# Three tiles of expert 0 between the last aggregation and the row scatters of the last batches

**Profile.** One profiled execution on the slowest core, in us unless ns is written; L12 is line 12 of the kernel. 1 busy time (PEld: TensorE's weight loads), 2 busy tenths in 40 slices (PEclk: granted clock), 3 DMA queues, 4 the chain that ended last, 5 costly groups with the idle time before them and its releaser, 6 DMA issues.

```text
span 462.1 us, 12320 instructions
## 1 busy us (share of the span) xinstructions
PE 433.1 (94%) x3484; PEld 417.6 (90%) x3485; DVE 325.0 (70%) x821; ACT 250.7 (54%) x607; POOL 322.1 (70%) x358
## 2 busy tenths in 40 slices
PE   9899989999999999859999999999999999999991
PEld 5699989999999999749999989999999999899990
DVE  4859879988888887642687767757667778476550
ACT  5844334454454443012776667666666667566660
POOL 3275588888888888663577777777757776677662
PEclk9999989999999999978999999999999999999996
DMA  7952444434454411122645435234353343122110
GB/s 240 366 184 91 139 137 139 138 138 146 170 171 168 150 60 47 59 86 80 185 130 167 151 108 194 80 121 138 92 169 89 110 134 103 51 84 68 44 45 1
DMA packets 40204, 57.48 MB, mean 124 GB/s; under 512 B 4718, under 2 KB 28910, under 8 KB 40176
## 3 DMA queue, kind: packets, MB, share of 16 engines
q1 hardware_dynamic: 28464, 33.90, 23.4%
q0 software_dynamic: 6624, 16.92, 10.1%
q10 hardware_dynamic: 5088, 6.30, 4.2%
HBM read 38.07 MB, written 20.35 MB: 126 GB/s over the span
## 4 chain that ended last, share of the span: by engine, by line
PE 32%; POOL 27%; issue 14%; DMA 13%; DVE 5%; POOLq 5%; SPq 2%; ACT 1%; DVEq 0%; ACTq 0%
PE ao_ps L502 11%; DMA rt<-expert_rows 10%; POOL res L1119 9%; PE pi_ps L481 9%; PE pj_ps L481 8%; POOL out L1099 6%; POOL hl_ L1114 4%; POOL tok_early L1124 4%; POOL expert_rows L1067 2%; DVE y L992 2%; PE ao_ps L498 2%; POOLq L1111 1%; DMA xt<-x_t 1%; PE zt_ps L403 1%; POOLq L1119 1%
## 5 line engine op out<-in xcount | busy, mean ns | idle before, releaser
L1099 POOL DMA_INDIRECT out<-y,tok x72 | 75.6, 1050 | 62.5 <-DVE y L992 50.6
L1067 POOL DMA_INDIRECT expert_rows<-x,slot_i x64 | 69.8, 1091 | 24.3 <-issue 20.9
L731 ACT ACTIVATE hr<-pj_ps,b_t 128x256 f32<-128x256 f32 x72 | 34.3, 476 | 71.7 <-PE pj_ps L583 68.2
L633 ACT ACTIVATE mj_h<-pj_ps,rs 128x264 fp32r<-128x264 f32 x64 | 30.8, 483 | 72.4 <-PE pj_ps L481 66.4
L982 DVE TENSOR_TENSOR hl_<-hr,hh 128x256 fp32r<-128x256 f32 x108 | 46.1, 427 | 28.0 <-ACT hh L734 24.9
L502 PE MATMUL ao_ps<-mj_l,adj_h 128*128 128x264 f32 x256 | 65.2, 285 | 0.0
L502 PE MATMUL ao_ps<-mj_h,adj_h 128*128 128x264 f32 x256 | 65.2, 285 | 0.0
L1059 POOL TENSOR_TENSOR x<-xin,mi 128x528 f32<-128x528 f32 x32 | 44.8, 1400 | 10.2 <-ACT xin L644 10.0
L502 PEld LDWEIGHTS ao_ps<-mj_h,adj_h 128*128 128x128 f32 x256 | 48.4, 189 | 0.0
L502 PEld LDWEIGHTS ao_ps<-mj_l,adj_h 128*128 128x128 f32 x256 | 48.3, 189 | 0.0
L598 PE MATMUL ao_ps<-ew_h,hh 128*128 128x256 f32 x152 | 45.6, 300 | 1.7 <-POOL hl_ L1114 1.2
(11 more groups left out here) (184 smaller groups left out, 1422.0 us busy)
## 6 DMA issues: line engine op xcount, KB each, us to landing
rt<-expert_rows SPq DMA_DIRECT2D x38, 260.0 KB
xt<-x_t SPq DMA_DIRECT2D x16, 512.0 KB, 4.8
xin<-x SPq DMA_DIRECT2D x16, 512.0 KB, 3.6
stage<-L_ffn_W ACTq DMA_DIRECT2D x12, 512.0 KB, 4.3
expert_rows<-filling SPq DMA_DIRECT2D x8, 260.0 KB, 3.3
stage<-L_ffn_W SPq DMA_DIRECT2D x4, 512.0 KB, 7.1
out<-y,tok POOLq DMA_INDIRECT x72
stage<-adj_t SPq DMA_DIRECT2D x2, 512.0 KB, 7.8
```

What stands on the lines that cost most here:

```text
L633: act.activation(mj_h[b % 2][:, t, :], pj_ps[t % 2][:, 0:GX], ACT.Identity, scale=rs1[b % 2][:, t:t + 1]).then_inc(s_mjh, 1)
L731: act.activation(hr[:, c, :], h_ps[c], ACT.Relu, bias=b1_t[:, bass.ds(e * KH + c, 1)]).then_inc(s_hr, 1)
L1067: pool.indirect_dma_start(out=rows, out_offset=bass.IndirectOffsetOnAxis(ap=slot_i[b % 2][:, t:t + 1].bitcast(U32), axis=0), in_=x1[b % X1 ...
L1099: pool.indirect_dma_start(out=out_rows, out_offset=bass.IndirectOffsetOnAxis(ap=tokens.bitcast(U32), axis=0), in_=values, in_offset=None, ...
```

**Starting point.**

| what | value |
|---|---|
| time, median of 3 runs | 463.42 us (462.21 to 464.21) |
| time of the profiled execution | 463.86 us |
| span in the profile | 462.1 us |
| TensorE (PE) busy | 433.1 us, 94% |
| VectorE (DVE) busy | 325.0 us, 70% |
| ScalarE (ACT) busy | 250.7 us, 54% |
| GpSimd (POOL) busy | 322.1 us, 70% |
| chain that ended last, by engine | PE 32%, POOL 27%, issue 14%, DMA 13% |
| span from 194.5 to 217.0 us | PE 16.77 of 22.50 us busy, POOL 11.82, DVE 7.76, ACT 3.29; mean granted clock 0.77 |

**Task.**

```python
# first layer: x is (16, 512, 256), adj is (512, 512)
xn = _layernorm(x)
mi, mj = xn @ Wi.T, xn @ Wj.T
deg = adj.sum(axis=1)
x = x + deg[None, :, None] * (mi + b) + einsum('ij,bjo->bio', adj, mj)
# second layer: 8 experts, 256 -> 512 -> 256
xf = _layernorm(x).reshape(8192, 256)
idx = argmax(xf @ Wg + bg, axis=-1)
for e in range(8):
    h = relu(xf @ W1[e] + b1[e])
    y = h @ W2[e] + b2[e]
    out = where((idx == e)[:, None], y, out)
x = x + out
```

**Patch.** The first three tiles of expert 0 (`EARLY = 3`) are run outside the loop, behind the last aggregation. Whether such a tile is complete is read from the number of tokens seen before batch B-3's ranks (tile 0) and before batch B-2's ranks (tiles 1 and 2), by `count_done`; a tile that is not complete reads a block of filling at the end of the table (`EMPTY`) instead of its rows, and the loop then runs it as before. The loop over expert 0 begins behind the complete ones (`table_i[:, 3]`), and its tile count is made smaller by them. The splitting of the weights of expert 0 moves into the last steps of the first stage, that of expert 1 to the early tiles, and the load of expert 2 to SyncE. In the early tiles VectorE does what GpSimd does for a tile in the loop (the low part of the last hidden chunk, the residual and the token numbers), and GpSimd issues the output scatters (`store_tile`) behind the last row scatters. The matmuls on constants of this stretch are gone. The number of tiles in an expert is now total // 256 + 1.

```diff
-    CAP = T + TILE
+    EARLY = 3
+    CAP = T + 2 * TILE
+    EMPTY = E * CAP - TILE
+            sp.wait_ge(s_const, CONSTS)
+            sp.dma_start(rows[EMPTY:EMPTY + TILE, :].rearrange("(t p) n -> p t n", p=P), filling[:]).then_inc(s_fill, 16)
...
-            sp.wait_ge(s_table, 1)
-            sp.wait_ge(s_const, CONSTS)
-            fill_behind(0)
-            sp.wait_ge(s_table, TABLE)
             sp.sem_inc(s_rt, 16)
+            sp.wait_ge(s_sc[0], scattered(B - 4))
+            sp.wait_ge(s_sc[1], scattered(B - 5))
+            sp.wait_ge(s_early_row, 1)
+            sp.wait_ge(s_fill, 16)
+            load_tile(0, early_row(0))
+            sp.wait_ge(s_sc[1], scattered(B - 3))
+            sp.wait_ge(s_early_row, EARLY)
+            for g in range(1, EARLY):
+                load_tile(g, early_row(g))
+            sp.wait_ge(s_ewl, QUARTERS)
+            load_expert(sp, 2, 0)
+            sp.wait_ge(s_table, 1)
+            fill_behind(0)
...
-                    sp.wait_ge(s_fill, 16 * (e + 1))
+                    sp.wait_ge(s_fill, 16 * (e + 2))
                         sp.wait_ge(s_sc[parity], 16 * NT * B // 2)
+                    first_row = sp.value_load(table_i[0:1, 3, bass.ds(e, 1)], min_val=0, max_val=(E - 1) * CAP + EARLY * TILE)
                     with sp.Fori(0, tiles) as n:
-                        g = base + n
-                        load_tile(g, e * CAP + n * TILE)
+                        load_tile(EARLY + base + n, sp.snap((first_row + n * TILE).with_bounds(min_val=0, max_val=E * CAP - TILE)))
...
+                if b == B - 2:
+                    pe.wait_ge(s_early, 1)
+                if b == B - 1:
+                    pe.wait_ge(s_early, 3)
+                if B - 3 <= b < B - 1:
+                    pe.matmul(so_far_ps, ones_b[:], seen[q][:], start=True, stop=True)
                 r = rank_ps.rearrange("p (t e) -> p t e", t=NT)
...
+                for s in range(1, B + 1):
                     for t in range(NT):
                         if s < B:
                             proj_j(s, t)
                             proj_i(s, t)
-                        if t == 2 and 2 <= s < B:
+                        if t == 2 and 2 <= s < B or t == NT - 1 and s == B:
                             ranks(s - 2)
                         if s <= B:
                             agg(s - 1, t, parts)
-                    if s >= B:
-                        keep_busy(16, idle_ps)
-                        ranks(s - 2)
...
-            pe.wait_ge(s_seen, 2 * B)
-            pe.wait_ge(s_slot, 2 * B)
-            pe.matmul(total_ps, ones_b[:], seen[B % 2][:], start=True, stop=True).then_inc(s_total, 1)
-            pe.wait_ge(s_table, TABLE)
+                transpose_rows(0)
+                pe.wait_ge(s_xg, NT * B)
+                pe.wait_ge(s_mjl, NT * B)
+                pe.wait_ge(s_ewl, QUARTERS)
+                first_layer(0, 0)
+                ranks(B - 1)
+                pe.wait_ge(s_x1, NT * B)
+                second_layer(0, 0, range(KH - 1))
+                transpose_rows(1)
+                second_layer(0, 0, range(KH - 1, KH))
+                pe.wait_ge(s_seen, 2 * B)
+                pe.wait_ge(s_slot, 2 * B)
+                pe.matmul(total_ps, ones_b[:], seen[B % 2][:], start=True, stop=True).then_inc(s_total, 1)
+                first_layer(1, 0)
+                transpose_rows(2)
+                second_layer(1, 0)
+                first_layer(2, 0)
+                second_layer(2, 0)
...
-            keep_busy(68)
-            transpose_rows(0)
...
+            pe.wait_ge(s_table, TABLE)
+            transpose_rows(EARLY)
...
                     hold(pe)
                     with pe.Fori(0, tiles) as n:
-                        ffn(base + n, e, i)
+                        ffn(EARLY + base + n, e, i)
...
+                if B - 6 <= s < B - 2:
+                    split_quarter(0, 0, s - (B - 6), None)
...
             for k in range(QUARTERS):
-                split_quarter(0, 0, k, None)
+                split_quarter(1, 1, k, None)
             normalise(0)
             copy_transposed(0)
             normalise(1)
+            hidden(0, 0)
+            copy_transposed(1)
+            normalise(2)
+            hidden(1, 0)
+            copy_transposed(2)
+            hidden(2, 0)
+            normalise(3)
+            copy_transposed(3)
+            normalise(4)
+            act.wait_ge(s_table, TABLE)
...
+                dve.wait_ge(s_hh, (KH - HALF_H) * (g + 1))
+                dve.tensor_tensor(hl_[:, KH - 1, :], hr[:, KH - 1, :], hh[:, KH - 1, :].bitcast(F32),
+                                  ALU.subtract).then_inc(s_hl3, 1)
+            def residual(g):
+                dve.wait_ge(s_rt, 16 * (g + 2))
+                dve.wait_ge(s_y, TH * (g + 1))
+                dve.tensor_tensor(res[:], rt[:, g % RING, :, 0:D], b2_sb[:, 0:D].unsqueeze(1).to_broadcast([P, TH, D]),
+                                  ALU.add).then_inc(s_free, 1)
+                dve.wait_ge(s_tok, g + 1)
+                dve.tensor_copy(tok_early[:].unsqueeze(2), rt[:, g % RING, :, D:D + 1].bitcast(I32)).then_inc(s_free, 1)
+            def take_early(g, done):
+                dve.tensor_scalar(early_row_i[:, g:g + 1], done[:, 0:1], float(g * TILE - EMPTY), float(EMPTY), ALU.mult, ALU.add).then_inc(s_early_row, 1)
+            def count_done(b):
+                dve.wait_ge(s_rank, b + 1)
+                if b == B - 3:
+                    dve.scalar_tensor_tensor(done_first[:], so_far_ps, float(TILE), first_expert[:], ALU.is_ge, ALU.mult).then_inc(s_early, 1)
+                    dve.wait_ge(s_early, 1)
+                    take_early(0, done_first[:])
+                else:
+                    dve.wait_ge(s_early, 1)
+                    for k in range(EARLY - 1):
+                        dve.scalar_tensor_tensor(done_more[:, k, :], so_far_ps, float((k + 2) * TILE), done_first[:], ALU.is_ge, ALU.mult).then_inc(s_early, 1)
+                    dve.wait_ge(s_early, EARLY)
+                    for k in range(EARLY - 1):
+                        take_early(k + 1, done_more[:, k, :])
+            def make_table():
+                dve.wait_ge(s_early, EARLY)
+                dve.tensor_tensor(done_early[:], done_more[:, 0, :], done_more[:, 1, :], ALU.add).then_inc(s_early, 1)
+                dve.wait_ge(s_early, EARLY + 1)
+                dve.tensor_tensor(done_early[:], done_early[:], done_first[:], ALU.add).then_inc(s_early, 1)
+                dve.wait_ge(s_total, 1)
+                dve.tensor_tensor(table_i[:, 0, :], total_ps, region[:, 0, :], ALU.add).then_inc(s_table, 1)
...
+                dve.scalar_tensor_tensor(table_i[:, 3, :], done_early[:], float(TILE), region[:, 0, :], ALU.mult, ALU.add).then_inc(s_table, 1)
+                dve.wait_ge(s_table, 4)
+                dve.scalar_tensor_tensor(table_f[:, 0, :], table_i[:, 2, :], 1.0, done_early[:], ALU.add, ALU.subtract).then_inc(s_base, 1)
...
+            dve.sem_inc(s_y, TH)
+            add_x1(B - 1, 0)
+            choose(B - 2)
+            count_chosen(B - 2)
+            shift2(B - 2)
+            add_x1(B - 1, 1)
+            statistics2(B - 1, 0)
+            add_x1(B - 1, 2)
+            count_done(B - 2)
+            find_slots(B - 2)
+            add_x1(B - 1, 3)
+            statistics2(B - 1, 1)
+            variance2(B - 1)
+            low_transposed(0)
+            choose(B - 1)
+            count_chosen(B - 1)
+            shift2(B - 1)
+            hidden_parts(0, range(HALF_H))
+            find_slots(B - 1)
+            hidden_parts(0, range(HALF_H, KH))
+            last_hidden_low(0)
+            low_transposed(1)
+            dve.wait_ge(s_b2, 32)
+            residual(0)
+            finish_tile(0)
+            make_table()
+            hidden_parts(1, range(KH))
+            last_hidden_low(1)
+            low_transposed(2)
+            residual(1)
+            dve.wait_ge(s_pi, NT * B)
+            split_quarter(1, 1, 0)
+            finish_tile(1)
+            hidden_parts(2, range(KH))
+            last_hidden_low(2)
+            residual(2)
+            split_quarter(1, 1, 1)
+            finish_tile(2)
+            for k in range(HALF_H, QUARTERS):
+                split_quarter(1, 1, k)
+            low_transposed(3)
...
+            pool.sem_inc(s_free, 2 * RING)
+            pool.sem_inc(s_tok, 1)
+            for t in range(TH):
+                scatter_out(filling[:, t, 0:D], filling[:, t, D:D + 1])
...
             scatter_rows(B - 3, range(HALF, NT))
+            scatter_rows(B - 2, range(1))
             scale2(B - 1)
-            scatter_rows(B - 2)
+            scatter_rows(B - 2, range(1, NT))
             scatter_rows(B - 1)
+            def store_tile(g):
+                for t in range(TH):
+                    pool.wait_ge(s_y, TH * (g + 1) + t + 1)
+                    hold(pool)
+                    scatter_out(y[:, t, :], tok[:, t:t + 1])
+            for g in range(EARLY):
```

(176 more changed lines are left out.)

78 lines of the change are left out of this document (32 added, 46 removed).

**Forecast.** Where the change acts, a chain of waits, not TensorE, was taken as the bound. 463.4 us, less 19.4 for three tiles, plus 3.5 for the later loop start, gave 447.5 us, range 443.5 to 454.0.

**Outcome.** Faster: a run takes 3.2% less time than it did.

The kernel after takes 447.82 us (median of 4 runs, 447.27 to 449.81); the kernel before takes 462.81 us (median of 4, 462.01 to 464.21). The ratio is 0.9675, 95% interval 0.9642 to 0.9708: 15.0 us less. The forecast was 447.5 us.

The account below looks back on a forecast made before the run.

Parts of the forecast that it names:

- The gap without expert work: Between the last aggregation matmul (194.27 us) and the first expert tile's transposes (217.00): 22.5 us without expert work, bound by waits.
- A tile of the loop is worth 6.45 us: In the expert loop, by GpSimd's output scatters, a tile takes 6.45 us; three tiles leaving the loop save 19.4 us.
- The three tiles are complete: Expert 0 has about 915 tokens; the third tile needs 768, in proportion there are 800: likely complete, the first two certainly.
- the loop starts 2 to 5 us later: At the loop's start, after the last row scatter and table: shared engines delay it 2 to 5 us, taken as 3.5.
- output scatters delay the next tile's output: In the gap, a tile's output scatters queue behind the row scatters on GpSimd and delay the next tile's output; no separate size.
- The work added in the first stage and at the start falls into idle time: In the aggregation stage and at the program's start, added work falls into idle time; no term in the sum.
- the term of +3.5 us: At the loop's start: the estimated delay of 2 to 5 us, entered in the sum as 3.5 us.
- the late first tile that the forecast counted: In the loop, a late first tile of expert 1, included in the 3.5 us taken for the later start.

**Why the prediction was right, and where two of its steps were wrong.**

The main cause of the outcome is the one that was forecast: three tiles of expert 0 run while TensorE would otherwise multiply constants, and the loop is three tiles shorter. With the early tiles left running on filling and none of them taken, the changed kernel took 467.8 us; with two taken 454.5; with three 447.8. That is 6.6 us for a tile and 20.0 us for three. But the time came out at the forecast value also because two steps missed in opposite directions, and that part is luck.

- The gap without expert work, 22.5 us bound by a chain of waits and not by TensorE: right. With TensorE's branch removed from the kernel before, and with it 4 us of its idle time, TensorE was through with its matmuls on constants 4.74 us before the first tile and waited for ScalarE's normalised rows; the kernel took 465.2 us (ratio 1.0043).
- A tile of the loop is worth 6.45 us: right, 6.6 by the medians of the runs, 6.455 before and 6.488 after by the traces.
- The three tiles are complete, from the bytes of expert 0's fourth output tile (0.15 of 0.26 MB, so some 915 tokens): right. GpSimd's residual for a loop tile is counted 33 times instead of 36.
- The three tiles need about 19.4 of the 22.5 us, and the loop starts 2 to 5 us later, taken as 3.5: this step had the wrong chain. The forecast took the last row scatter for what starts the loop and asked how much it would be delayed. The fair comparison is the kernel before with one part of the change alone, the two output scatters of filling issued at the start of the program. Against it the last row scatter is not delayed at all (205.08 us against 205.39), yet the loop's first transposes start at 218.45 us against 212.85, 5.6 us later. The rows of the loop's first tile had been normalised since 214.6 us. What is late is TensorE: its three tiles take from 192.28 to 215.9 us, 23.6 instead of 19.4, with waits of 0.78, 1.05 and 0.73 us for ScalarE and VectorE in them and the last ranks and totals between them, and then come 2.56 us on leaving its branch. Almost as late is VectorE, whose low part of the tile's rows is ready at 220.69 us. It stands behind the output of the third early tile, which waits until 218.01 us for the scatters of the second to land. That output scatters delay the next tile's output the forecast had said, but not that the loop's first tile waits behind it. The first tile's first layer then runs mostly at the lower clock, 1.4 us more. By the ratios the whole rearrangement with no tile taken costs 9.9 us over the kernel with only the filling scatters moved.
- The work added in the first stage and at the start falls into idle time: nearly true of its cost, but it missed a gain. From the aggregation at about 46 us to the last one TensorE takes 145.1 us in the kernel after, against 144.1 in the kernel with only the filling scatters moved, so about 1 us is added. GpSimd's first indirect DMA had 4.69 us of issue before it, later ones 0.18 to 0.31. Before, the first one was a row scatter in the middle of the first stage (51.71 us); it held up the scale of the next batch (ScalarE waited 4.48 us for it) and lengthened a step of TensorE's from 2.9 to 4.7 us, with the granted clock at 0.50 from 66 to 68 us behind it. The change moves two scatters of filling to the start of the program, where GpSimd idles. That move alone took the kernel before from 463.9 to 458.9 us (3.3 to 6.9 us less), a third of the change's whole gain. In the traces 2.3 us of it are there at the last aggregation; most of the rest lies in matmuls on constants that had the lower clock in one execution and not in the other.

So by the ratios the term of +3.5 us stands for +9.9 - 5.1 = +4.8 us. By the traces of the kernels before and after it is +3.1: the loop's first output scatter starts 2.02 us later, and the loop's tiles lose another 1.07 us, of which 0.5 are in the first two tiles of expert 1, the late first tile that the forecast counted. The sum was near for a reason that the prediction didn't have.

With TensorE's branch removed from the kernel after, it took 447.1 us, not told apart from 447.8. The 2.56 us were gone, but the lower clock came earlier (0.50 from 192 to 200 us), and TensorE then waited 1.18 us for VectorE's low part behind the early tiles' output scatters. Whether the wait is worth anything once that chain is shorter stays open, and so does what part of the 9.9 us is the clock: neither was measured by itself.

The Trainium skill's page "Runtime: NRT & Kernel Launch", section "Instruction fetch mechanics", says that a taken branch whose target lies outside the fetched window stalls the engine until the code has come. The trace agrees in kind: 2.56 us (3.96 us in the kernel before) of idle issue on leaving the branch, and none with the branch removed. That it is code that the engine waits for, no run here shows.

**What to carry to other kernels.**

Work pulled forward into a gap keeps its worth only as long as the gap's own chain still ends last. Here the engines that ran the pulled tiles became what ends the gap. So add up the pulled tiles at their first, unpipelined pace, with the waits between engines (23.6 us here), and not at the loop's (19.4). Then follow every engine from its last piece of pulled work to the first piece of the loop: VectorE's was held by a scatter that had to land.

Look at every engine's first use of an expensive kind of instruction. A large "issue" before the first of a kind and little before the second may be worth moving to where the engine idles, as was done here with two scatters of filling. And when a change has several parts, run the one that looks harmless alone, before crediting the gain to the main one.

**What the runs showed of the hardware that was not expected.**

- The first indirect DMA on GpSimd had 4.69 us (4.52 in a second kernel with the same order) of issue before it, later ones 0.18 to 0.31. Issued at 6.16 us, at the start of the program, the first had only 1.15 us before it, and behind the two scatters GpSimd had nothing to do until 12.52 us. So the issue time was smaller there, and not only better placed; no run shows why. The Trainium skill's "GPSIMD Engine Reference", section "Instruction dispatch", says that the first call of a freshly loaded GpSimd kernel pays about 6 us for loading code, with no instruction in the profile; the 4.69 us look like that and the 1.15 us do not, and no run here shows that it is code that is loaded.
- Matmuls on constants did not keep the clock up over a wait. With 4.74 us between their end and the first tile, the granted clock was 0.68 from 214 to 216 us and 0.50 to 220, and the tile's pairs were 0.43 us apart. A wait that long is not needed: with TensorE's branch removed from the kernel after, TensorE was busy up to the loop's first transposes and then waited 0.69 and 1.18 us, and its clock was 0.73 from 220 to 222 us and 0.50 from 222 to 224.
